# Attention steps with the exponential's score ahead of the maximum's, a set of weighted sums between the two steps of a pair, and routing blocks spread over other steps

## The edit

Within a step, each `pex` matmul now comes ahead of the chunk that was in front of it, and the wait for the exponential ahead of both. The weighted sums of the pair before are issued behind the even step of a pair, not behind the odd one; the last set of a batch becomes a block `l` ahead of step 1 of the next batch (it was the end of step 31), and the copies of finished sums out of `pav` move by one step. Blocks of the routing and the projections' partners are put ahead of other steps (W, P, C, O, N, E, t), and one VectorE instruction of the approximate root is dropped, its conversion now made by the instruction ahead of it.

```diff
--- before.py
+++ after.py
@@ -1046,19 +1046,20 @@
 
 
 
-    SIDE = {0: ("o3", "g3", "v0", "C0"), 1: ("a0", "C1"), 2: ("d0", "v1", "C2"), 3: ("a1", "C3"), 4: ("H0", "n0"), 5: ("P0", "h0", "t0"),
-            6: ("q0", "s0", "W0", "W1"), 7: ("Q0", "P1", "P2"), 8: ("q1", "P3"), 9: ("u0", "Q1"), 10: ("k0",), 11: ("r0", "K0"),
-            12: ("k1", "g0"), 13: ("K1",), 14: ("y0", "S0"), 15: ("w0", "S1"), 16: ("y1", "p0", "S2"), 17: ("w1", "S3"),
-            18: ("O0", "p1", "S4"), 19: ("B0", "S5"), 20: ("O1", "N0", "g1"), 21: ("B1",), 22: ("N1",), 23: ("N2",), 24: ("X0",),
-            25: ("T0", "x0"), 26: ("Z0", "X1"), 27: ("z0", "g2"), 28: ("T1", "x1"), 29: ("Z1",), 30: ("z1",), 31: ("E0",)}
-    BATCH = {"o": -1, "g3": -1, "d": -1, "t": -1, "s": -1, "u": -1, "r": -1, "y": -1, "w": -1, "p": -1, "N": -1, "X": -1, "T": -1, "x": -1,
+    SIDE = {0: ("v0", "C1"), 1: ("l0", "o3", "g3", "a0", "C2"), 2: ("v1", "C3"), 3: ("d0", "a1"),
+            4: ("H0", "n0"), 5: ("P0", "h0"), 6: ("q0", "t0"), 7: ("s0", "Q0", "W0"), 8: ("q1", "W1"), 9: ("u0", "Q1", "P1"),
+            10: ("k0", "P2"), 11: ("r0", "K0", "P3"), 12: ("k1", "g0"), 13: ("K1",), 14: ("y0", "S0"), 15: ("w0", "S1"),
+            16: ("y1", "p0", "S2"), 17: ("w1", "S3"), 18: ("O0", "p1", "S4"), 19: ("N0", "S5"), 20: ("B0", "g1"), 21: ("O1", "N1"),
+            22: ("B1",), 23: ("N2",), 24: ("X0",), 25: ("T0", "x0"), 26: ("Z0", "X1"), 27: ("z0", "g2"), 28: ("T1", "x1"), 29: ("Z1",),
+            30: ("z1", "E0"), 31: ("C0",)}
+    BATCH = {"l": -1, "o": -1, "C0": -1, "g3": -1, "d": -1, "t": -1, "s": -1, "u": -1, "r": -1, "y": -1, "w": -1, "p": -1, "N": -1, "X": -1, "T": -1, "x": -1,
              "Z": -1, "z": -1, "E": -1, "C": -2, "H": -2, "h": -2, "P": -2, "W": -2, "S": -2, "O": -2, "B": -2,
              "g": 0, "v": 1, "a": 1, "n": 2, "q": 2, "k": 2, "Q": 2, "K": 2}
-    ENDING = ("-1 o3", "-1 g3", "-2 C0", "-2 C1", "-1 d0", "-2 C2", "-2 C3", "-2 H0", "-2 P0", "-2 h0", "-1 t0", "-1 s0", "-2 W0", "-2 W1",
+    ENDING = ("-1 l0", "-1 o3", "-1 g3", "-2 C1", "-1 d0", "-2 C2", "-2 C3", "-2 H0", "-2 P0", "-2 h0", "-1 t0", "-1 s0", "-2 W0", "-2 W1",
               "-2 P1", "-2 P2", "-2 P3", "-1 u0", "-2 O0", "-2 B0", "-2 O1", "-2 B1", "-1 r0", "-2 S0", "-2 S1", "-2 S2", "-2 S3", "-2 S4",
               "-2 S5", "-1 y0", "-1 w0", "-1 p0", "-1 y1", "-1 w1", "-1 p1", "-1 N0", "-1 N1", "-1 N2", "-1 X0", "-1 T0", "-1 x0", "-1 Z0",
-              "-1 z0", "-1 X1", "-1 T1", "-1 x1", "-1 Z1", "-1 z1", "-1 E0")
-    LAST = ("C0", "C1", "C2", "C3", "H0", "h0", "P0", "W0", "W1", "P1", "P2", "P3", "S0", "S1", "S2", "O0", "B0", "S3", "S4", "S5", "O1", "B1")
+              "-1 z0", "-1 X1", "-1 T1", "-1 x1", "-1 Z1", "-1 z1", "-1 E0", "-1 C0")
+    LAST = ("C1", "C2", "C3", "H0", "W0", "W1", "P0", "h0", "P1", "P2", "P3", "S0", "S1", "S2", "O0", "B0", "S3", "S4", "S5", "O1", "B1")
     RING = 1
     DX = H1 * L // P
     PASS = 16 * NG // RING
@@ -1269,7 +1270,7 @@
         def _(dve):
             mc, fc, bc = Chain(dve, S["mchain"]), Chain(dve, S["front"]), Chain(dve, S["back"])
             v = nc.vector
-            FRONT, BACK = 14, 14
+            FRONT, BACK = 13, 14
 
             def carry():
 
@@ -1287,8 +1288,7 @@
                     fc.step(ins)
                     fc.step(v.tensor_scalar(ve[:, :], mv[:, :, 1], EPS, None, ALU.add))
                     fc.step(v.tensor_copy(it[:, :], ve[:, :].bitcast(I32)))
-                    fc.step(v.tensor_scalar(it[:, :], it[:, :], -0.5, float(0x5f3759df), ALU.mult, ALU.add))
-                    fc.step(v.tensor_copy(ri[:, :], it[:, :]))
+                    fc.step(v.tensor_scalar(ri[:, :], it[:, :], -0.5, float(0x5f3759df), ALU.mult, ALU.add))
                     return
                 y = ri[:, :].bitcast(F32) if j == 1 else rs[:, :]
                 for i in range(2 if j == 1 else 1):
@@ -1307,6 +1307,7 @@
                     bc.step(v.tensor_scalar(zu[:, :, 0:E1], zu[:, :, 0:E1], 1.0, None, ALU.add))
                     v.reciprocal(sc[:, :, 0:E1], zu[:, :, 0:E1]).then_inc(S["s_done"], 1)
                 elif j == 1:
+                    bc.base, bc.n = BACK * r, 1
                     dve.wait_ge(S["s_done"], r + 1)
                     carry()
                     for i in range(CT):
@@ -1563,8 +1564,8 @@
                 if pair == 0:
                     act.wait_ge(S["pT_free"], U * b + u + 1)
                 nc.scalar.activation(pT[:, u % 2, 2 * pair:2 * pair + 2, :], pex[pair][:, :, :], ACT.Exp, scale=SCALE).then_inc(S["ex_out"], 1)
-                if n in (9, 17, 25):
-                    o_out(b, (n - 9) // 8)
+                if n in (8, 16, 24):
+                    o_out(b, n // 8 - 1)
 
             def shown(b):
                 act.wait_ge(S["mt_mm"], b + 1)
@@ -1638,6 +1639,9 @@
                         pe.wait_ge(S["zu_out"], CT * (b - 1))
 
             def task(b, s, kind, j):
+                if kind == "l":
+                    av(b, s, U - 1)
+                    return
                 if kind not in "vqkyHOTZ":
                     return
                 misc_free(b, kind, j)
@@ -1719,23 +1723,21 @@
                 u, pair = n // 2, n % 2
                 if type(b) is int and (b, n) == (0, 0):
                     pe.wait_ge(S["filled"], 6)
+                if n == 0:
+                    pe.wait_ge(S["mrow_in"], 48 * (b + 1))
+                pe.wait_ge(S["ex_out"], STEPS * b + n + 1)
                 for k in range(2):
-                    if ahead:
-                        chunk(ahead[0], ahead[1], CPS * ahead[2] + k)
-                    if n == 0 and k == 0:
-                        pe.wait_ge(S["mrow_in"], 48 * (b + 1))
-                    if k == 0:
-                        pe.wait_ge(S["ex_out"], STEPS * b + n + 1)
                     head = GH * (u // 4) + 2 * pair + k
                     mm = nc.tensor.matmul(pex[pair][:, k, :], ks[0:KS + PARTS, s, head, (u % 4) * P:(u % 4 + 1) * P],
                                           qs[0:KS + PARTS, s, head, :], start=True, stop=True)
-                mm.then_inc(S["ex_mm"], 1)
+                    if k == 1:
+                        mm.then_inc(S["ex_mm"], 1)
+                    if ahead:
+                        chunk(ahead[0], ahead[1], CPS * ahead[2] + k)
                 if n == TURN and b_more(b):
                     turned(b + 1)
-                if pair == 1 and u > 0:
+                if pair == 0 and u > 0:
                     av(b, s, u - 1)
-                if n == STEPS - 1:
-                    av(b, s, u)
 
             def turned(b):
                 pe.wait_ge(S["mp_done"], b + 1)
```

## What the kernel has to compute

```python
def _L1_xattn_ref(query, key, value, Wq, bq, Wk, bk, Wv, bv, Wo, bo):
    q = _split_heads(jnp.einsum('bsf,of->bso', q_in, Wq) + bq)
    k = _split_heads(jnp.einsum('bsf,of->bso', k_in, Wk) + bk)
    v = _split_heads(jnp.einsum('bsf,of->bso', v_in, Wv) + bv)
    scores = jnp.einsum('bhqd,bhkd->bhqk', q, k) * scale
    attn = jax.nn.softmax(scores, axis=-1)
    out = jnp.einsum('bhqk,bhkd->bhqd', attn, v)
    ...
def _L1_ffn_ref(x, w_gate, w_shared_up, w_shared_down, w_up, w_down):
    shared = jax.nn.silu(g_s) * y_s @ w_shared_down
    scores = jax.nn.sigmoid(x_flat @ w_gate)
    _, topk_idx = jax.lax.top_k(scores, TOPK)
    # w: the chosen scores over their sum; pos: rank within the expert; rows beyond CAP = 256 dropped
    x_disp = jnp.zeros((E, CAP, C), x.dtype).at[flat_e, pos].set(x_flat[token_ids], mode='drop')
    ...
```

## The kernel as it stood

| what | value |
|---|---|
| median of 3 runs (lowest to highest) | 2746.53 us (2740.69 to 2756.08) |
| profiled execution: its own time, span | 2753.53 us, 2751.8 us |
| busy, share of the span: PE, DVE, ACT, POOL | 84%, 66%, 43%, 45% |
| attention stage, 1900 to 2000 us: PE, DVE, ACT busy | 93.50, 69.79, 55.61 us |
| the same, 1600 to 1700 us | 91.55, 69.63, 53.04 us |
| granted TensorE clock in these two stretches | 1.00, 0.98 |

### Profiler output for the unedited kernel

How to read it: one execution, slowest core, us unless ns; L and a number is a source line. 1 busy time by engine, 2 the same in 40 slices (tenths; PEclk the granted TensorE clock), 3 DMA queues, 4 the chain that set the end, 5 groups by cost and what they waited for, 6 DMA issues and landing times. The chain is left out here.

```text
span 2751.8 us, 39023 instructions
## 1 busy us (share of the span) xinstructions
PE 2317.9 (84%) x10629; PEld 1089.3 (40%) x10664; DVE 1810.2 (66%) x4052; ACT 1195.9 (43%) x1683; POOL 1245.5 (45%) x1754
## 2 busy tenths in 40 slices
PE   5899896588888859999999999999999994789981
PEld 5666665244444412233332333333332221455551
DVE  7899998666666557577766666776676743344441
ACT  4332433344444414565555555555555571223330
POOL 2777772244444342334444544334455334455552
PEclk9999998799999978999999999999999996899996
DMA  6433525795000055556654654555456311899997
GB/s 247 134 99 103 160 95 197 216 302 191 0 0 0 0 107 102 106 99 157 152 149 145 168 122 129 144 135 129 112 127 118 76 57 47 230 279 284 286 263 143
DMA packets 255891, 386.00 MB, mean 140 GB/s; under 512 B 36707, under 2 KB 144739, under 8 KB 253712
## 3 DMA queue, kind: packets, MB, share of 16 engines
q1 hardware_dynamic: 205520, 276.78, 38.1%
q0 software_dynamic: 50240, 107.80, 16.1%
HBM read 215.49 MB, written 202.10 MB: 152 GB/s over the span
## 5 line engine op out<-in xcount | busy, mean ns | idle before, releaser
L1403 DVE TENSOR_REDUCE att_mx<-att_pm 128x1 f32<-128x512 f32 x1024 | 650.0, 683 | 338.8 <-PE att_pm L1698 324.1
L1565 ACT ACTIVATE att_pT<-att_pex 128x1024 f32<-128x1024 f32 x512 | 524.4, 1027 | 490.0 <-PE att_pex L1730 490.0
L1698 PE MATMUL att_pm<-att_ks,att_qs 96*128 96x512 bf16 x1024 | 405.8, 397 | 87.9 <-DVE att_mx L1403 60.2
L1730 PE MATMUL att_pex<-att_qs,att_ks 99*128 99x512 bf16 x1024 | 385.2, 383 | 2.6 <-DMA att_qs<-att_mrow 1.3
L448 PE MATMUL ssm_y<-arena 128*128 128x288 f32 x1280 | 325.5, 412 | 37.7 <-POOL arena L390 10.0
L448 PEld LDWEIGHTS ssm_y<-arena 128*128 128x128 f32 x1280 | 240.8, 191 | 122.2 <-POOL arena L391 21.6
L1432 POOL TENSOR_TENSOR att_pad<-att_zero 128x1 f32<-128x1 f32 x128 | 25.1, 196 | 574.1 <-ACT att_on L1515 368.8
L1714 PE MATMUL att_pav<-att_pT,att_va 128*32 128x512 f32 x2048 | 277.7, 615 | 3.4 <-ACT att_pT L1565 1.7
L1698 PEld LDWEIGHTS att_pm<-att_ks,att_qs 96*128 96x128 bf16 x1024 | 99.3, 97 | 433.5 <-DVE att_mx L1403 367.3
L1489 POOL DMA_INDIRECT slot_rows<-att_xr,att_target x192 | 188.7, 983 | 63.2 <-issue 63.2
L891 ACT ACTIVATE ffn_th<-ffn_pg,ffn_cc 128x512 f32<-128x512 f32 x128 | 87.9, 687 | 245.5 <-PE ffn_pv L947 245.5
(11 more groups left out here) (255 smaller groups left out, 3826.2 us busy)
## 6 DMA issues: line engine op xcount, KB each, us to landing
slot_rows<-ffn_blank SPq DMA_DIRECT2D x8, 4616.0 KB, 46.2
moe_xg<-slot_rows SPq DMA_DIRECT2D x64, 577.0 KB, 10.9
qk_parts<-att_prt SPq DMA_DIRECT2D x64, 384.0 KB, 2.5
att_qs<-qk_parts SPq DMA_DIRECT2D x192, 128.0 KB, 4.5
att_ks<-qk_parts SPq DMA_DIRECT2D x192, 128.0 KB, 7.4
ssm_wf<-in_L_ffn_w_gv SPq DMA_DIRECT2D x16, 1024.0 KB, 7.2
weighted<-att_on POOLq DMA_DIRECT2D x64, 256.0 KB, 2.7
moe_wu<-in_L_ffn_w_up SPq DMA_DIRECT2D x64, 256.0 KB, 6.3
```

Source lines behind the costliest of these rows:

```text
L1403: nc.vector.tensor_reduce(mx[:, c:c + 1], pm[c % 2][:, :], AX.X, ALU.max).then_inc(S["mx_out"], 1)
L1565: nc.scalar.activation(pT[:, u % 2, 2 * pair:2 * pair + 2, :], pex[pair][:, :, :], ACT.Exp, scale=SCALE).then_inc(S["ex_out"], 1)
L1698: nc.tensor.matmul(pm[c % 2][:, :], qs[0:KS, s, j, q * P:(q + 1) * P], ks[0:KS, s, j, :], start=True, stop=True).then_inc(S["mx_mm"], 1)
L1730: mm = nc.tensor.matmul(pex[pair][:, k, :], ks[0:KS + PARTS, s, head, (u % 4) * P:(u % 4 + 1) * P], qs[0:KS + PARTS, s, head, :], start=Tr ...
```

## Forecast, written ahead of the run

TensorE was taken to bound the attention stage. A gain of 83 us from chunks going two by two, less 16 us of new waits, made 67 us, so 2680 us was forecast, range 2635 to 2745.

## Measured

New time over old: 1.0116, so slower.

The changed kernel took 2779.51 us (median of 4, 2776.65 to 2790.49) against 2746.84 us before: a ratio of 1.0116, 95% interval 1.0076 to 1.0155. The change makes the kernel slower by about 33 us, where 67 us of gain were forecast. The two profiled executions, from which all that follows is read, lie 23.1 us apart (spans of 2751.8 and 2774.9 us).

The account below looks back on a forecast made before the run.

Parts of the forecast that it names:

- TensorE's order sets the pace of the stage: Attention stage: TensorE sets the pace; a batch of 64 chunk matmuls takes 79.4 us, sixteen about 1270 us.
- Chunks two by two no longer wait for maxima: In 12 pairs per batch with a TensorE block in front, 0.43 us of lost time goes: 83 us in all.
- The swap within a step is neutral: Swapping score and chunk inside a step on TensorE is by itself nearly neutral.
- The sums wait for the odd exponential: Sums follow the odd exponential by one step: 0.43 us of new wait in up to 4 pairs without a block.
- Plus places where ScalarE has a copy in front: Added waits of the sums where ScalarE copies first; with the odd exponential's waits, 1 us per batch, 16 us.
- The spread of the blocks is off the path: The spread blocks, like the removed VectorE conversion, are off the path; no time was put on them.
- The strongest way to the other side: Sums wait 0.6 us in nearly every pair, 154 us against 83 gained: about 2818 us; chance of slower 0.12.

## Review

### Why the prediction was wrong

The main cause of the slower time: ScalarE's copy of finished weighted sums, which the change moves one step ahead, waits for its single buffer until a store has landed that GpSimd issued behind twelve scatters of rows, and the router's matmuls on TensorE wait behind that copy. With that store alone issued three steps earlier, the changed kernel took 0.9902 of the time of the kernel before (2734.83 us), against 1.0075 for the changed kernel itself beside the same kernel before, and 1.0116 in the first comparison. With the copies alone put back by a step it took 0.9899 (2733.28 us).

What each part cost can be worked out from the traces: the distance between the starts of two successive matmuls, less the shortest usual one of the same pair of tiles (the third percentile over all the profiles of this study). Summed over the whole attention stage, in us:

| time lost in front of and within | before | changed | store earlier | copies put back |
|---|---|---|---|---|
| chunks | 133 | 71 | 81 | 91 |
| sets of weighted sums | 128 | 121 | 121 | 124 |
| the router's matmuls behind ScalarE's copy of transposed rows | 3 | 57 | 5 | 6 |
| all others | 40 | 80 | 87 | 70 |
| length of the stage | 1218 | 1241 | 1205 | 1201 |

The change gains 62 and 7 us and loses 54 and 41; with 3 us less for the shortest distances themselves the stage is 23 us longer, as the profiled executions are (2751.8 and 2774.9 us). The medians lie 33 us apart, since the profiled execution of before was slower than its median and that of the changed kernel was its fastest.

- **TensorE's order sets the pace of the stage, at 79.4 us a batch.** Right: the longer stage accounts for all of the longer time.
- **Chunks two by two no longer wait for maxima: 83 us of gain.** The mechanism was right, the size somewhat too large: 62 us. The idle time of the chunks' weight loads before a maximum fell from 224.1 us in 363 waits to 98.8 us in 169, in 800 us, but this overstates the gain, since the weight loads of the exponential's score wait 109.7 us for exponentials in its place.
- **The swap within a step is neutral.** Right: alone it gave 0.9979 (0.9952 to 1.0005).
- **The sums wait for the odd exponential.** It was put in at up to 0.43 us in four pairs. It hardly occurs: the page of the changed kernel has 6.9 us of waits of the sums for exponentials over the whole span.
- **"Plus places where ScalarE has a copy in front", together 1 us a batch, 16 us.** This is the step that failed. It looked at ScalarE's copies only for their length and not for what they wait for themselves. In front of and among the router's matmuls the loss rose from 3 to 57 us; with the store issued earlier it is 5. A warning stood in the trace of before. The copy began about 5.8 us after the store was issued in most batches, and the store had landed at most 1.9 us ahead of it in nine of twelve; in the other three the copy already waited 1 to 2 us, behind the router's copy, where it held up nothing. A copy one step ahead, in front of the router's, had to wait.
- **Left out altogether: what the sums had covered.** A set of sums takes TensorE 1.07 us, and where it stood it hid other waits. Without it in step 31, the first score of a batch waits for the row of maxima (8.2 us in 800), and without it ahead of step 30 the transposition of the maxima waits for VectorE (9.4 us, 0.2 before). With TensorE's new order but the old table of blocks both waits are there too (7.9 and 9.9 us); with the swap alone the first is not and the second is 3.0 us. So they come from the sums' new places. Not all of the 41 us is of this kind: 11 us are waits of the projections from the context for ScalarE (5 us before, 16 after), and they are back at 5 with the copies put back.
- **The spread of the blocks is off the path.** Wrong, though it does not show in the result, since the changed kernel has the right place. With only VectorE's reciprocal of the denominators put back from step 6 to 5, the changed kernel with its copies put back went from 0.9899 to 1.0040 of before, about 39 us. TensorE's new order with the reciprocal in its old place gains nothing; the reciprocal's new place with the old order was not run, nor was the dropped conversion by itself.

The strongest way to the other side that was named, sums that wait 0.6 us in nearly every pair because ScalarE's copies stand ahead of the odd exponential, did not happen. The result came from a wait of an engine that is 43% busy for a store issued by one that is 45% busy.

How much of the 41 us could be had by moving further blocks was not tried. Why the changed kernel's wait differs between batches, from 0.7 to 6.0 us, stays open.

### What to carry to other kernels

When a block moves on one in-order engine, look at what every block that moves with it waits for, and how much slack that wait had: a copy that comes just as its buffer is free has none (here 0.02 us in one batch and 1.9 us at most), and whatever stands behind it on its engine inherits the wait. Work that fills a place also hides waits there, so a move of filler has two prices, at the place it leaves and along every chain that starts from it (here copy, store, load, reciprocal). If a good reordering comes out slower, look in the new trace for one long wait per period before taking the reordering back; here moving one DMA issue turned 1.0075 into 0.9902.

### What was not expected of the hardware

In seven of the sixteen batches TensorE's wait cost more than its length, since the granted clock fell behind it. The stretches around one of these waits in the changed kernel (busy us and counts of each engine, granted clock, DMA share, GB/s):

```profile
core 0: us, PE busy (x) PEld busy (x) DVE busy (x) ACT busy (x) POOL busy (x), PEclk, DMA share, GB/s
...
1670.00:1675.80 5.80, 2.65 (x18) 0.94 (x17) 2.23 (x4) 2.08 (x5) 0.46 (x2) 1.00 0.58 220
1675.80:1679.70 3.90, 3.90 (x8) 2.49 (x9) 0.00 (x0) 1.57 (x2) 0.26 (x1) 0.57 0.16 67
1679.70:1683.00 3.30, 3.30 (x21) 1.33 (x20) 1.96 (x4) 1.80 (x3) 0.00 (x0) 1.00 0.00 0
```

After 3.15 us without a matmul the granted clock was 0.50 of full speed from 1675.8 to 1678.8 us, the lower of the two levels (1.2 instead of 2.4 GHz), and 1.00 again from 1679.7. The eight matmuls took 4.08 us, where they take 2.42 us with the wait gone: 1.7 us on top of 3.2. This happened in seven of the twelve batches with the wait, after 3.1 to 5.5 us without a matmul, and makes 12 of the 57 us. In the other five the eight matmuls took the usual 2.42 us, after waits of 1.1 to 2.2 us in four and of 3.4 us in one, so the length of the wait alone does not tell. The Trainium skill, "TensorE: Matmul & The Clock Gate", Part 1, gives 1.2 GHz as the state after idle time and 2.4 GHz as the one after sustained activity; the trace agrees with its two levels.

The store of 256 KB issued behind the scatters took 3.5 to 8.2 us from issue to landing in the twelve batches. In each of them it landed 0.2 to 0.9 us behind the last of the scatters. The next store from the same buffer, issued with no scatter just ahead of it, took 2.3 us in every batch. So the store waited for the scatters in front of it, as far as these times tell; what slowed the scatters themselves was not separated. The Trainium skill, "DMA: Bandwidth & Descriptors", "Two DMAs through the same engine are not ordered", says that within one queue of one DMA engine descriptors start in order, though they need not end so; the landings here fit a store that starts behind the scatters.
